# A four-layer graph kernel: its preparation, the ends of its groups and the passage to its pool stage put in another order, and one store moved

**Profiler page.** One profiled execution on the slowest core, in us unless ns is written; L12 is line 12 of the kernel. 1 busy time (PEld: TensorE's weight loads), 2 busy tenths in 40 slices (PEclk: granted clock), 3 DMA queues, 4 the chain that ended last, 5 costly groups with the idle time before them and its releaser, 6 DMA issues.

```text
span 1971.5 us, 32498 instructions
## 1 busy us (share of the span) xinstructions
PE 1599.8 (81%) x9151; PEld 932.1 (47%) x9161; DVE 1253.7 (64%) x3492; ACT 707.4 (36%) x1113; POOL 562.4 (29%) x792
## 2 busy tenths in 40 slices
PE   4699999764576447659999899979999999975897
PEld 3477677521232122325666466657844444432454
DVE  5499999853566346646555666634269999953333
ACT  2344444232344224421333322346646555520000
POOL 3323332355433553341000000023300000046654
PEclk9899999876787678869999999989999999997999
DMA  4487877522222222212222222234400000023442
GB/s 140 169 294 278 293 268 276 181 66 67 72 64 62 62 71 71 60 62 78 96 96 90 70 89 92 85 86 123 127 17 0 11 5 5 11 73 105 131 133 80
DMA packets 126758, 205.03 MB, mean 104 GB/s; under 512 B 11424, under 2 KB 95008, under 8 KB 118512
## 3 DMA queue, kind: packets, MB, share of 16 engines
q1 hardware_dynamic: 102192, 172.58, 25.5%
q0 software_dynamic: 11840, 25.52, 4.3%
q10 hardware_dynamic: 12672, 6.29, 1.1%
HBM read 178.13 MB, written 26.21 MB: 104 GB/s over the span
## 4 chain that ended last, share of the span: by engine, by line
PE 56%; issue 16%; DVE 14%; another core or an unknown queue 7%; ACT 2%; POOL 2%; DMA 1%; DVEq 0%; SPq 0%; POOLq 0%; ACTq 0%
PE bank L667 23%; PE bank L615 7%; PE bank L557 6%; PE bank L737 6%; DVE partsA L2045 5%; PE bank L804 3%; PE bank L586 3%; PE bank L562 2%; PE bank L542 2%; DVE cand L1521 2%; PE bank L522 2%; PE bank L512 1%; PE bank L805 1%; ACT first L901 1%
## 5 line engine op out<-in xcount | busy, mean ns | idle before, releaser
L667 PE MATMUL bank<-partsB,panel 128*128 128x387 bf16 (+1 forms) x2048 | 364.9, 337 | 54.2 <-issue 35.9
L667 PEld LDWEIGHTS bank<-partsB,panel 128*128 128x128 fp8e4 x2048 | 203.2, 100 | 211.6 <-issue 66.7
L804 PE MATMUL bank<-wide,partsA 128*128 128x512 f32 x512 | 263.3, 596 | 7.4 <-ACT rows L1086 5.4
L901 ACT ACTIVATE first<-bank 128x512 fp8e4<-128x512 f32 x256 | 151.9, 597 | 321.1 <-remote 163.2
L586 PE MATMUL bank<-panel,tri 128*128 128x512 fp8e4 x256 | 106.9, 419 | 192.5 <-ACT first L901 112.0
L1659 DVE TENSOR_TENSOR gath<-gath,bank 128x512 f32<-128x512 f32 x240 | 161.6, 678 | 148.6 <-remote 118.4
L1521 DVE MAX8 cand<-bank 128x8 f32<-128x128 f32 x1024 | 217.1, 279 | 41.9 <-POOL found L1195 22.2
L615 PE MATMUL bank<-first,partsB 128*128 128x512 fp8e4 x768 | 234.2, 419 | 6.0 <-issue 5.7
L557 PE MATMUL bank<-partsA,panel 128*128 128x387 bf16 x1024 | 217.7, 335 | 24.0 <-DVE cand L1521 14.2
L871 ACT ACTIVATE panel<-bank 128x1024 fp8e4<-128x1024 bf16 x128 | 130.7, 1023 | 175.7 <-PE bank L542 175.7
L667 PE MATMUL bank<-partsA,panel 128*128 128x384 bf16 x1024 | 174.1, 329 | 3.7 <-DVE gath L1659 2.0
(11 more groups left out here) (278 smaller groups left out, 2158.9 us busy)
## 6 DMA issues: line engine op xcount, KB each, us to landing
rows<-in_adj SPq DMA_DIRECT2D x64, 1024.0 KB, 7.3
panel<-adjT_panels SPq DMA_DIRECT2D x96, 512.0 KB
panel<-adjT_panels SPq DMA_DIRECT2D x128, 256.0 KB, 2.8
adjT_panels<-panel SPq DMA_DIRECT2D x32, 512.0 KB, 3.0
gath<-pool_features,idx_now POOLq DMA_INDIRECT x160
overflow_maxima<-wide POOLq DMA_DIRECT2D x1, 2048.0 KB, 19.4
pool_features<-gsc ACTq DMA_DIRECT2D x8, 256.0 KB, 2.3
rows<-overflow_maxima SPq DMA_DIRECT2D x8, 256.0 KB
```

Source lines behind the costliest of these rows:

```text
L667: i = pe.matmul(bank[q][:, 0:3 * w], panel[:, q, j, :], of_block if w < FE else parts_of[u][:, j, :], start=(j == 0), stop=(j == NT - 1))
L804: pe.matmul(o[:, :], zs[:, q % 2, :], zT[:, c * 512:(c + 1) * 512], start=True, stop=False)
L901: act.activation(first_slot[:, j % SLOTS, :], tri_bank[j % 2][:, :], ACT.Relu, saturate=False).then_inc(s_first, 1)
```

**Timings so far.**

| | before |
|---|---|
| time, median of 3 runs | 1973.93 us (1971.33 to 1976.95) |
| time of the profiled execution | 1973.16 us |
| its span | 1971.5 us |
| TensorE matmul / weight load busy | 1599.8 us (81%) / 932.1 us (47%) |
| VectorE busy | 1253.7 us (64%) |
| ScalarE / GpSimd busy | 707.4 us (36%) / 562.4 us (29%) |
| chain that ended last | TensorE 56%, "issue" 16%, VectorE 14%, "another core or an unknown queue" 7% |
| line 615, selection on TensorE | 768 matmuls, 234.2 us |
| line 1277, gathers by GpSimd | 160 issues, 974 ns each |

**Computes.**

```python
h = jnp.maximum(_layernorm(x, axis=-1), 0.0)
...
h = input @ weight
out = jnp.maximum(adj @ h + bias, 0.0)
return _graph_pool(out, adj)      # of each row i: the maximum of out[j] over all j with adj[i, j] != 0
```

**Patch.**

- Preparation: the statistics of the next group are taken before the norm of the present one, in two buffers; x comes in three transfers with semaphores of their own, so that the first stages no longer wait for the weights; the transposes of the first tile stand between the groups; the loops of TensorE and ScalarE are written out.
- Ends of groups in the first pass: GpSimd's index copies go behind its count for the next group's first tile, and the overflow marks are made tile by tile.
- Passage: six triangle blocks and four selections come ahead of the flag; the last group's own rows and split go to VectorE; the gathers no longer wait for the flag.
- Pool stage: the maxima of compacted rows are taken in blocks 23 to 26 in place of 21 to 24, tile 2's in 27 to 29 in place of 26 to 28, and GpSimd stores the former behind the gathers of the fourth tile in place of the third.
- Not shown below: blank rows are cleared and stored ahead of the preparation's split, and VectorE's chain to the flag is interleaved otherwise.

```diff
...
-        ISTEPS_OF_LIST = 11
+        ISTEPS_OF_LIST = 7
+        EARLY = 4
...
-            sp.dma_start(X[:, G:NT, :], xr[:, G:NT, :]).then_inc(s_loaded, 16)
+            sp.dma_start(X[:, G:2 * G, :], xr[:, G:2 * G, :]).then_inc(s_more_rows[0], 16)
+            sp.dma_start(X[:, 2 * G:NT, :], xr[:, 2 * G:NT, :]).then_inc(s_more_rows[1], 16)
...
-            def aux0(g, peeled):
-                aux_transposes(0, g)
-                aux_products(0, g)
-            turns(pe, aux0)
-            pe.wait_ge(s_loaded, 16 * 9)
...
+            for g in range(NG):
+                aux_transposes(0, g)
+                if 2 <= g < 6:
+                    transposes(0, 0, g - 2)
+                aux_products(0, g)
+            pe.wait_ge(s_loaded, 16 * 8)
...
+            for j in range(AHEAD):
+                tri_block(0, j)
+            pe.wait_ge(s_agg, NT + 2)
+            for j in range(EARLY):
+                select(0, j)
+                if j < 2:
+                    tri_block(0, j + AHEAD)
             pe.wait_ge(s_counted, 3 * NG + 1)
             pe.transpose(psW[0:NG, 0:P], group_longest[:, :], ident[:, :]).then_inc(s_listT, 1)
-            pe.wait_ge(s_list_idx, ISTEPS_OF_LIST * NG)
-            pe.matmul(bank[0][:, 0:NT], tri[:, :], is_over[:, :], start=True, stop=False)
-            pe.matmul(bank[0][:, 0:NT], ones_bf[:, :], over_before[:, :], start=False, stop=True).then_inc(s_prefix, 1)
+            pe.wait_ge(s_is_over, 7 * NG)
+            pe.matmul(over_prefix, tri[:, :], is_over[:, :], start=True, stop=False)
+            pe.matmul(over_prefix, ones_bf[:, :], over_before[:, :], start=False, stop=True).then_inc(s_prefix, 1)
...
-            for j in range(2, AHEAD):
-                tri_block(0, j)
             pe.wait_ge(s_flag, 1)
...
+            first_std_of(0)
+            for g in range(NG):
+                if g + 1 < NG:
+                    first_std_of(g + 1)
                 hT_of(0, g)
-                if not (peeled or second):
+                if g > 1:
                     part1(0, g - 2)
-                if not peeled:
+                if g > 0:
                     part0(0, g - 1)
-            turn(0, True)
-            turn(1, False, True)
-            with act.Fori(2, NG) as g:
-                turn(g, False)
+                if 2 <= g < 6:
+                    evac_chunk(0, 0, g - 2)
...
+            for j in range(AHEAD):
+                first_block(0, j, True)
+            feat_store(NG - 1)
+            part0(1, NG - 1)
+            act.wait_ge(s_deg_taken, NG)
+            act.activation(DSTD[:, :], DEG[:, :], ACT.Sqrt).then_inc(s_sstd, 1)
+            part1(1, NG - 1)
...
+            def indices(g):
+
+                pool.wait_ge(s_list_idx, ISTEPS_OF_LIST * g + 4)
+                pool.sem_inc(waited["pool"], 1)
+                pool.tensor_copy(grp(IDX, g), list_idx[:, :, :]).then_inc(s_list_idx, 1)
+                recs = grp(rec, g)
+                pool.tensor_copy(recs[:, :, 0, 0:OVER], blank_now[:, :, MAIN:LIST]).then_inc(s_list_idx, 1)
+                pool.wait_ge(s_list_idx, ISTEPS_OF_LIST * g + 6)
+                pool.sem_inc(waited["pool"], 1)
+                pool.tensor_tensor(recs[:, :, 1, 0:OVER], blank_now[:, :, MAIN:LIST], recs[:, :, 0, 0:OVER],
+                                   ALU.subtract).then_inc(s_list_idx, 1)
+                pool.wait_ge(s_list_idx, ISTEPS_OF_LIST * (g + 1))
...
+                if q > 0:
+                    pool.wait_ge(s_is_over, 7 * g + 2 * q - 1)
+                    pool.tensor_tensor(over_before[:, ds(t, 1)], over_before[:, ds(t - 1, 1)], is_over[:, ds(t - 1, 1)],
+                                       ALU.subtract).then_inc(s_is_over, 1)
...
+                if q == 0 and not peeled:
+                    indices(g - 1)
...
+                pool.wait_ge(s_found, t + 1)
+                pool.sem_inc(waited["pool"], 1)
+                pool.tensor_copy(is_over[:, ds(t, 1)], found[:, q, NT + MAIN:NT + MAIN + 1]).then_inc(s_is_over, 1)
...
-                pool.wait_ge(s_list_idx, ISTEPS_OF_LIST * g + 4)
-                pool.tensor_copy(grp(IDX, g), list_idx[:, :, :]).then_inc(s_list_idx, 1)
...
             turns(pool, turn)
-            own_rows(NG - 1)
-            split(1, NG - 1)
-
-            pool.wait_ge(s_blank, 32)
+            indices(NG - 1)
+
             pool.wait_ge(s_feat, 16 * NG)
-            pool.wait_ge(s_loaded, 16 * 9)
-            pool.wait_ge(s_flag, 1)
+            pool.wait_ge(s_loaded, 16 * 8)
...
                     gathers(g, q)
                     if q == 1:
                         overflow_gathers(g)
-                    if q == 2:
+                    if q == 3:
                         store_overflow(g)
...
+            def first_stats(g, r):
+
+                if not isinstance(g, int) or g > 0:
+                    dve.wait_ge(s_mv, g)
+                if not isinstance(g, int) or g > 1:
+                    dve.wait_ge(s_norm, g - 1)
+                dve.sem_inc(waited["dve"], 1)
+                for q in range(G):
+                    i = dve.bn_stats(st[:, q, :], X[:, ds(g * G + q, 1), :].rearrange("p a f -> p (a f)"))
+                i.then_inc(s_stats, 1)
+                dve.wait_ge(s_stats, g + 1)
+                dve.sem_inc(waited["dve"], 1)
+                for q in range(G):
+                    i = dve.bn_aggr(first_mv[r][:, q, :], st[:, q, :])
+                i.then_inc(s_mv, 1)
+
+            def first_norm(g, r):
+
+                dve.wait_ge(s_std, g + 1)
+                if not isinstance(g, int) or g > 0:
                     dve.wait_ge(s_norm, g)
+                dve.reciprocal(rstd[:, :], first_std[r][:, :]).then_inc(s_rstd, 1)
+                dve.wait_ge(s_rstd, g + 1)
+                if not isinstance(g, int) or g > 0:
                     dve.wait_ge(s_hTp, g)
-                dve.tensor_copy(xg[:, :, :], grp(X, g)).then_inc(s_x, 1)
-                normalise(0, g)
-                if not peeled:
-                    operand(0, g - 1)
-            turns(dve, turn)
+                dve.sem_inc(waited["dve"], 1)
+                for q in range(G):
+                    i = dve.tensor_scalar(hn[:, q, :], X[:, ds(g * G + q, 1), :].rearrange("p a f -> p (a f)"),
+                                          first_mv[r][:, q, 0:1], rstd[:, q:q + 1], ALU.subtract, ALU.mult)
+                i.then_inc(s_norm, 1)
+
+            first_stats(0, 0)
+            dve.wait_ge(s_more_rows[0], 16)
+            first_stats(1, 1)
+            first_norm(0, 0)
+            dve.wait_ge(s_more_rows[1], 16)
+            with dve.Fori(0, NG // 2 - 1) as h:
+                for r in range(2):
+                    first_stats(2 * h + r + 2, r)
+                    first_norm(2 * h + r + 1, 1 - r)
+                    operand(0, 2 * h + r)
+            first_norm(NG - 1, 1)
+            operand(0, NG - 2)
             operand(0, NG - 1)
+            dve.wait_ge(s_loaded, 16 * 8)
...
+            for k in range(3):
+                list_max(NG - 1, G - 1, k)
+            dve.tensor_scalar(NOROW[:, :], DEG[:, :], 0.0, -FLT_MAX, ALU.is_equal, ALU.mult).then_inc(s_deg, 1)
...
+            dve.tensor_tensor(grp(wide, NG - 1), gsc[:, :, 0:F],
+                              grp(own_listed, NG - 1).unsqueeze(2).to_broadcast([P, G, F]), ALU.mult).then_inc(s_own, 1)
...
+            dve.tensor_tensor(rem[:, :, :], gsc[:, :, :], part(1, NG - 1, 0), ALU.subtract).then_inc(s_rem, 1)
             dve.wait_ge(s_missing, 1)
             dve.tensor_copy(control[:, :], psT[0:1, 0:1 + 2 * NG]).then_inc(s_flag, 1)
+            dve.wait_ge(s_p1, 2 * NG)
+            dve.tensor_tensor(part(1, NG - 1, 2), rem[:, :, :], part(1, NG - 1, 1), ALU.subtract).then_inc(s_parts, 1)
...
-                    for q, j0 in ((0, 11), (1, 17), (2, 26)):
+                    for q, j0 in ((0, 11), (1, 17), (2, 27)):
                         if j0 <= j < j0 + 3:
                             tree(g, q, j - j0, None if last else (g + 1, q))
-                    if 21 <= j < 25:
-                        overflow_maxima(g, j - 21)
+                    if 23 <= j < 27:
+                        overflow_maxima(g, j - 23)
...
```

More of the change, by code:

```diff
@@ L189, in program @@
         own_code = D2INV
+        first_mv = [mv, d2[:, :, 0:nc.vector.BN_AGGR_DIM]]
+        first_std = [std, v[0]]
         sg = sb("sg", [P, G, TOP], F32)
@@ L201, in program @@
         first_slot = first[:, :, :, :].rearrange("p a b i -> p (a b i)").rearrange("p (s n) -> p s n", s=SLOTS)
+        over_prefix = psT[:, 64:64 + NT]
         sq_junk = bank[4][:, :].rearrange("p (q f) -> p q f", q=G)
@@ L206, in program @@
         s_first_rows = sem("first_rows_loaded")
+        s_more_rows = [sem(f"other_rows_loaded{i}") for i in range(2)]
         s_w0 = sem("first_weights_loaded")
@@ L268, in program @@
         s_over = sem("overflow_chain")
+        s_is_over = sem("row_overflows_chain")
         s_prefix = sem("overflow_prefix_in_psum")
@@ L549, in product_chunk @@
```

(108 more changed lines are left out.)

20 lines of the change are left out of this document (1 added, 19 removed).

**Effect.** Change in run time: -3.9%.

The kernel takes 1896.40 us (median of 8 runs, 1891.42 to 1899.44) after 1973.53 us before (8 runs, 1970.47 to 1978.99): a ratio of 0.9607, with a 95% interval from 0.9592 to 0.9622. The profiled execution took 1901.05 us with a span of 1899.3 us. Matmuls on TensorE are busy for 1591.3 us (84%), VectorE for 1256.3 us (66%): the work is what it was, and the time came out of waits. The execution whose trace is shown was 4.7 us slower than the median, so that the traces account for 72.2 of the 77.1 us.

A forecast was written before the change was run, and what follows sets the result against it. The prediction took the first three stages, about 900 us, to be limited by order rather than one engine's work. Savings of 24 (preparation), 11 (first pass), 8 (passage) and 12 us (pool stage) sum to 55, giving 1919 us, range 1893 to 1944.

The forecast's parts named there:

- Pool stage, forecast 12 us: Pool stage: moving the fourth tile's five gathers out of the long burst saves 1 to 2 us a group, 12 us in all.
- the five come back as a burst of their own: Pool stage: the five gathers leave the long burst (6 us less) but form their own, leaving 1 to 2 us a group.
- The two blocks' delay: Pool stage: the store of compacted maxima comes two blocks later, which costs 2 us a group.
- First pass, forecast 11 us: First pass: seven group ends, where VectorE stands 1.78 us for GpSimd's count behind the index chain, give about 11 us.
- Preparation, forecast 24 us: Preparation: about 14 us from a faster pace of groups and about 10 us from weights and transposes, 24 us together.
- the pace: Preparation: with the next group's statistics taken ahead, VectorE's own work sets the pace; 8 groups save about 14 us.
- the weights and transposes: Preparation: not waiting for the weights and doing the first tile's transposes in the gaps give about 10 us more.
- 3.5 to 4 us a group: Preparation: estimate of VectorE's own work for each group, expected to replace the 5.80 us between groups' statistics.
- Passage, forecast 8 us: Passage: four selections, 0.9 us each, and four triangle products ahead of the flag, where the prefix product waited 2.15 us: 8 us.
- The strongest way to the other side: Moved gathers starve engines twice a group, by 10 us, and longer code delays preparation: about 1990 us; chance of slower 0.05.

**Why the prediction was right, and where its terms were off.**

The time was forecast to fall by 55 us to 1919 us, and it fell by 77 us to 1896.4 us, inside the range (1893 to 1944 us) but near its lower end. The main cause is that GpSimd's long burst of gathers, in which the other engines all but stand, became shorter in each group, because the store of the compacted maxima no longer holds up the fourth tile's five gathers: with the pool stage's order alone put back the kernel took 1933.6 us, so that this part is worth 37 us of the 77. The second is a wait for a store of blank rows: with that store alone put back the kernel took 1914.2 us, 18 us more. With the index copies alone put back it took 1908.0 us, 12 us more. No kernel put the preparation or the passage back as a whole; what they gave is read from the two traces, and the parts need not add up.

That the time lies inside the range is in part luck: no term was near. By the traces the first pass gave 12 us more than forecast and the pool stage 13.5 us more, the preparation 6 us and the passage 7 us less, and 5 us lie in code that the change leaves alone.

- *Pool stage, forecast 12 us: right mechanism, mis-sized.* The traces show 25.5 us, the kernel with the old order 37 us; the changed kernel's own trace is among the longer ones in this stage (416.0 us for groups 1 to 7, 406 to 410 us in three other kernels with that order). The forecast took 6 us off a group for the five gathers and gave back 2 us for the later store and most of the rest for the gathers' own burst; the step that failed is that last one, "the five come back as a burst of their own. I count 1 to 2 us a group". As a second burst, begun 5.3 us after the first one's end, the five cost little: within one, ScalarE waited 1.1 us at most. With only the maxima moved back, and the store left behind the fourth tile, groups took 58.1 us in place of 64.0 us, about the 6.25 us that five gathers take to issue. A kernel with one gather a tile in place of five, whose groups were 19.3 us shorter for 16 gathers less, shows that it is the gathers that the engines stall for. The two blocks' delay, for which I had deducted 2 us, showed no clear effect of its own.
- *What the gathers hold is open.* ScalarE, which takes a block in some 0.87 us otherwise, starts one only each 4 to 9 us within a burst, on an event that the trace calls remote, 1.7 to 5.9 us after TensorE's last matmul. The Trainium skill's page "Runtime: NRT & Kernel Launch" says in "Instruction fetch mechanics" that a taken branch out of the window of loaded instructions forces a fetch. The jump at the loop's turn can't be the whole cause here: group 1 is written out on VectorE and ScalarE and the first turn of the loop on TensorE, so that none of the three had jumped back, and it took 62.0 us from store to store as well.
- *First pass, forecast 11 us: too small, measured 22.6 us.* The waits at the ends of groups were read rightly: six of the seven show them, at 1.8 us each, 10.7 us together. But one wait of the same kind was missed: GpSimd's first count waited for its own store of 2 MB, and VectorE 11.46 us with it. The diff moved that store to the start, and the prediction gave it no term. With the store put back alone, that wait was 14.8 us. With the index copies put back alone, VectorE waited 7.1 us in seven waits, so that most of the 10.7 us are these copies; the rest may be the overflow marks, which no kernel put back.
- *Preparation, forecast 24 us: too large, measured 18.3 us.* Of the forecast, 14 us were the pace and 10 us the weights and transposes. The step that failed is that VectorE's own work is "3.5 to 4 us a group": it was 5 us, and the pace gave 5 us. VectorE does set the pace now, as forecast, but its norm takes 2.76 us where two of GpSimd's instructions run beside it and 1.11 us where none does; without that difference a group would take 3.3 us. The earlier start of group 1, mostly the wait for the weights, gave 9 us and the transposes about 9 us; some 4.5 us were lost again at the end, where VectorE waits for GpSimd's remainders.
- *Passage, forecast 8 us: wrong, measured 0.7 us.* The step that failed is that work which TensorE does ahead of the flag was counted as time. But VectorE takes the blocks, and it first finishes the flag and spends 4.4 us on the selection of overflows; four banks hold no more than four selections. Group 0 then lost 3.6 us, its overflow gathers and those of the third and fourth tile now being one burst (16 issues where there were 11 before the store). With the pool stage's order alone put back, group 0 took 45.8 us in place of 51.2 us, so that this loss comes with that order.

The strongest way to the other side, that the moved gathers would starve the engines twice in each group and the longer straight code delay the preparation, did not come: the second burst is short, the groups are shorter by about the five gathers, and the preparation ends 18.3 us sooner.

**What to carry to other kernels.**

Where one engine's long run of transfers slows all others, count what stands in that run and move out of it whatever can be issued while the others have work in hand; here, issuing five gathers ahead of a wait, in place of behind it, was worth about 6 us in each group but the first. When work is taken ahead of a flag, follow it to the engine that consumes it, and count its buffers: here, four selections ahead left the passage 0.7 us shorter. And look for a transfer that an engine waits for at the head of a stage: VectorE waited as long for one store of blank rows (11.5 us) as at six ends of groups together (10.7 us).

**What the hardware showed that I had not expected.**

A gather in GpSimd's long run lengthened a group by about as much as its own issue takes: 1.2 us (55.3 us with 5 overflow gathers, 60.3 us with 9) for 1.25 us from one issue to the next. The DMA engines were busy for only 0.24 of the pool stage (windows of the changed kernel, between the ends of its groups 0 and 7), and five gathers issued 5 us behind the run did not stall ScalarE.

VectorE's scaling with two scalars, 128 x 128 in f32, took 340 ns in the median and up to 1255 ns in the preparation. The long ones lie where GpSimd runs tensor instructions. The Trainium skill's page "SBUF — State Buffer" says, in "Who interferes with whom", that VectorE's `tensor_scalar` can, in its two-port modes, take the port pair that it shares with GpSimd, and that the one who comes second fully blocks. The trace agrees in the times: two GpSimd instructions of 1.13 us each overlap a norm of 2.76 us, one a norm of 1.93 us before the change, and none that of 1.11 us. That the ports are the cause was not tested.
